# Clearing a stage's semaphores in the next stage, choosing the second layer's experts inside its attention, and handing expert numbers to ScalarE

### What is the reference?

```
x = x + gate(group_norm(x))                 # layer 0, two spatial and channel gates
x = self_attention(x)                       # layer 1, 8 heads, every image by itself
t = tokens(x)
t = t + windowed_attention(ln(t))           # layer 2, causal window of 64
t = t + experts2(ln(t))                     # top 2 of 16 experts
t = t + causal_linear_attention(ln(t))      # layer 3
t = t + experts3(ln(t))                     # top 1 of 8 experts
```

```
gate_logits = x @ gate_weight.T                    # 4096 x 16
top_vals, top_idx = jax.lax.top_k(gate_logits, 2)
routing_w = softmax(top_vals)
mask = any(top_idx[:, :, None] == arange(16))      # who chose which expert
h = silu(x @ w1[e].T)                              # for the chosen pairs only
h_mean = sum over the choosers of h / max(count, 1)
out = sum over k of routing_w[k] * (h_mean @ w2[e].T)[top_idx[k]]
```

### Which lines change?

**Semaphores.** `stage` no longer opens the second Block. A new object `signals` keeps the last stage's semaphores allocated, and the next stage's POOL stream clears them: in `attend` 27 behind its memsets, in `expert_sums` 39 behind `cast_constants`, in `mix_means` 28, in `attend_linear` 13 behind its memsets, in `expert_outputs` those of `attend_linear` behind `cast_constants`. The last stage's are not cleared.

**Choosing.** Layer 2's choice is made by `choose_step`, 12 steps for a group of tiles. The groups of tiles 0 to 8, 8 to 16, 16 to 24 and 24 to 28 are chosen by DVE at the ends of `attend`'s slots (one step in each of the slots 104 to 115, 120 to 131 and 136 to 147, two in each of 148 to 153), and tiles 28 to 32 at the start of `expert_sums` (`choose_last`). Layer 3 still chooses all at once.

**Numbering.** `number_tiles` is now ACT's: 16 activations for a chunk, each with one tile's number as an immediate scale, 64 of 128x80 in layer 2 and 32 of 128x40 in layer 3. `numbers` is laid out anew, so that DVE's part of it is contiguous, and PE reads each moving row in two runs.

**Layer 3's expert weights** are issued at the head of SP's stream in `attend_linear`; their own Block is gone.

**The last sum** is now inside `expert_outputs`: SP waits for the scatters and reads `outputs` back, DVE multiplies and adds in one instruction for each tile (32 of 128x128), and PE, ACT and SP go on as before, with four result buffers in place of eight.

```diff
+    def clear(self, pool):
+        for s in self.used:
+            pool.sem_clear(s)
...
         yield sb, sem
-        with nc.Block() as block:
-            @block.gpsimd
-            def _(pool):
-                for s in taken:
-                    pool.sem_clear(s)
+    signals.retire(held, used)
...
+                def choose(s):
+                    for g, tiles in enumerate(GROUPS2[:-1]):
+                        last = g == len(GROUPS2) - 2
+                        i = s - 4 * (IMAGES + tiles.stop // 2 - 1 + 7) - 4 * last
+                        for step in (2 * i, 2 * i + 1) if last else (i,):
+                            if 0 <= step < STEPS:
+                                dve.wait_ge(logits_taken, tiles.stop // 2)
+                                if STEPS * g + step > 0:
+                                    dve.wait_ge(choice_stepped, STEPS * g + step)
+                                choose_step(nc, dve, step, tiles, logits, *choice, consts["index"][:, 0:E2],
+                                            choice_stepped)
...
+                    choose(s)
...
+STEPS = 12
+GROUPS2 = [slice(0, 8), slice(8, 16), slice(16, 24), slice(24, 28), slice(28, 32)]
...
-    numbers = room_too[:, 0:2 * tile_rows].rearrange("p (i t a n) -> p i t a n", i=2, t=CHUNK, a=2)
+    numbers = room_too[:, 0:2 * tile_rows].rearrange("p (i a t n) -> p i a t n", i=2, a=2, t=CHUNK)
...
-    def number_tiles(pool):
+    def number_tiles(act):
         for q in range(CHUNKS):
             at = q % (TILES // CHUNK) * CHUNK
-            pool.wait_ge(tile_hot_ready, q + 1)
-            nc.gpsimd.tensor_tensor(numbers[:, q % 2, :, 1, :], tile_hot[:, q % 2],
-                                    over(number16[:, at:at + CHUNK, None], [128, CHUNK, tiles]), ALU.mult)\
-                .then_inc(tile_numbers, 1)
+            act.wait_ge(tile_hot_ready, q + 1)
+            for j in range(CHUNK):
+                last = nc.scalar.activation(numbers[:, q % 2, 1, j, :], tile_hot[:, q % 2, j, :], ACT.Copy,
+                                            scale=float(at + j))
+            last.then_inc(tile_numbers, 1)
...
-            nc.vector.tensor_scalar(numbers[:, q % 2, :, 0, :], tile_hot[:, q % 2], consts["next"][:, 0:1], None,
+            nc.vector.tensor_scalar(numbers[:, q % 2, 0], tile_hot[:, q % 2], consts["next"][:, 0:1], None,
                                     ALU.mult).then_inc(own_numbers, 1)
...
                 for r in range(BODY):
-                    pool.wait_ge(stored[r], 16 * S3 // BODY)
+                    sp.wait_ge(stored[r], 16 * S3 // BODY)
+                for g in range(8):
+                    sp.dma_start(gathered[:, 4 * g:4 * g + 4, :],
+                                 outputs[512 * g:512 * g + 512, :].rearrange("(a p) c -> p a c", p=128))\
+                        .then_inc(read_back[g], 16)
...
                 for g in range(8):
-                    at = slice(4 * g, 4 * g + 4)
-                    dve.wait_ge(arrived[g], 16)
-                    nc.vector.tensor_tensor(gathered[:, at, :], gathered[:, at, :],
-                                            weight[:, at, None].to_broadcast([128, 4, C]), ALU.mult).then_inc(scaled, 1)
-                    dve.wait_ge(scaled, g + 1)
-                    nc.vector.tensor_tensor(tokens[:, at, :], tokens[:, at, :], gathered[:, at, :],
-                                            ALU.add).then_inc(added, 1)
+                    dve.wait_ge(read_back[g], 16)
+                    for t in range(4 * g, 4 * g + 4):
+                        last = nc.vector.scalar_tensor_tensor(out=tokens[:, t, :], in0=gathered[:, t, :],
+                                                              scalar=weight[:, t:t + 1], in1=tokens[:, t, :],
+                                                              op0=ALU.mult, op1=ALU.add)
+                    last.then_inc(added, 1)
...
-        with nc.Block() as block:
-            @block.sync
-            def _(sp):
+        def load_experts(sp):
...
```

More of the change, by code:

```diff
@@ L876, in _, with attend_linear @@
                             take_logits(n - 6)
-def attend_linear(nc, xf, tokens, rows, table, w, consts, parity, o_bias, gate, logits, ps):
+                    choose(s)
+def attend_linear(nc, xf, tokens, rows, table, load_experts, w, consts, parity, o_bias, gate, logits, ps):
     ident = consts["ident"]
@@ L1366, in ordering @@
     by_expert = [128, experts, TILES]
-    chosen = [sb(f"chosen{k}", wide, BF16) for k in range(taken)]
-    select = sb("select", wide, BF16) if taken > 1 else chosen[0]
+    if choice:
+        chosen, select, top, work = choice
+    else:
+        chosen = [sb("chosen0", wide, BF16)]
+        select, top = chosen[0], sb("top", [128, taken, TILES])
     logits = sb("logits", wide) if bias is not None else given
@@ L1461, in link, with choose_last @@
         dve.wait_ge(chained, link_count[0])
+    def choose_last(dve):
+        for i in range(STEPS):
+            choose_step(nc, dve, i, GROUPS2[-1], given, chosen, select, top, work, consts["index"][:, 0:experts],
+                        chosen_ready)
+            dve.wait_ge(chosen_ready, i + 1)
+        nc.vector.tensor_tensor(first[:], top[:, 1, :], top[:, 0, :], ALU.subtract).then_inc(gap_ready, 1)
     def choose(dve):
-        if bias is not None:
-            link(dve, nc.vector.tensor_tensor(logits[:], given[:], over(bias[:, None, :]), ALU.add))
+        link(dve, nc.vector.tensor_tensor(logits[:], given[:], over(bias[:, None, :]), ALU.add))
@@ L1466, in choose @@
         index = over(consts["index"][:, None, 0:experts])
[L1467 to L1472, removed]
-            picked = nc.vector.tensor_tensor(chosen[k][:], index, over(first[:, :, None]), ALU.is_equal)
-            if taken == 1:
-                picked.then_inc(chosen_ready, 1)
-                dve.wait_ge(chosen_ready, 1)
-            else:
-                link(dve, picked)
-            if k + 1 < taken:
-                link(dve, nc.vector.scalar_tensor_tensor(
-                    out=less[:].rearrange("p t e -> p (t e)"), in0=chosen[k][:].rearrange("p t e -> p (t e)"),
-                    scalar=MASKED, in1=work[:].rearrange("p t e -> p (t e)"), op0=ALU.mult, op1=ALU.add))
-                work = less
@@ L1484, in choose @@
[L1484 to L1489 removed]
+        link(dve, nc.vector.tensor_reduce(out=top[:, 0, :], in_=logits[:], axis=AX.X, op=ALU.max))
@@ L1881, in _ @@
                 down(S3 - 1, BODY - 1)
+                for g in range(8):
+                    pe.wait_ge(added, g + 1)
+                    if g >= 2:
+                        pe.wait_ge(taken, g - 1)
+                    for a in range(4):
+                        mm = nc.tensor.transpose(ps[:, LAST + g % 2, a * 128:(a + 1) * 128], tokens[:, 4 * g + a, :],
+                                                 consts["ident"][:])
+                    mm.then_inc(last_turned, 1)
             @block.scalar
@@ L1888, in _ @@
                 exponential(act)
+                number_tiles(act)
                 take(0, 0)
@@ L1899, in _ @@
                 slot_loop(act, S3, step)
+                for g in range(8):
+                    act.wait_ge(last_turned, g + 1)
+                    if g >= 4:
+                        act.wait_ge(written[g - 4], 16)
+                    nc.scalar.activation(result[:, g % 4, :], ps[:, LAST + g % 2, :], ACT.Copy).then_inc(taken, 1)
             @block.vector
```

161 lines of the change are left out of this document (91 added, 70 removed).

### Where does the old version spend its time?

How to read it: one execution, slowest core, us unless ns; L and a number is a source line. 1 busy time by engine, 2 the same in 40 slices (tenths; PEclk the granted TensorE clock), 3 DMA queues, 4 the chain that set the end, 5 groups by cost and what they waited for, 6 DMA issues and landing times. The chain is left out here.

```text
span 1006.3 us, 21765 instructions
## 1 busy us (share of the span) xinstructions
PE 759.4 (75%) x7877; PEld 582.0 (58%) x7877; DVE 624.5 (62%) x1440; ACT 415.7 (41%) x801; POOL 462.9 (46%) x576
## 2 busy tenths in 40 slices
PE   1256899999999999997537998673988872677753
PEld 1123566767667777775436887532766651666652
DVE  1556467777766666663798887563566656656634
ACT  0145255555555444443304665302766650322321
POOL 0035302222237767767067777003655543677740
PEclk9988599999999999998657999766999995899995
DMA  6900000000000000000001113206000000111115
GB/s 179 304 0 1 1 1 2 2 2 2 2 2 2 13 12 12 18 13 27 1 0 48 51 52 50 11 3 186 8 17 18 17 28 5 38 45 43 43 23 167
DMA packets 35965, 36.47 MB, mean 36 GB/s; under 512 B 4515, under 2 KB 28056, under 8 KB 35876
## 3 DMA queue, kind: packets, MB, share of 16 engines
q1 hardware_dynamic: 30756, 25.29, 8.4%
q0 software_dynamic: 5120, 9.98, 4.8%
HBM read 26.86 MB, written 8.91 MB: 36 GB/s over the span
## 5 line engine op out<-in xcount | busy, mean ns | idle before, releaser
L796 DVE TENSOR_REDUCE attend_negmax<-ps 128x4 f32<-128x1024 f32 (+1 forms) x128 | 139.8, 1092 | 100.5 <-PE ps L536 99.6
L719 ACT ACTIVATE attend_prob<-ps 128x1024 f32<-128x1024 f32 (+1 forms) x128 | 110.5, 864 | 161.8 <-PE ps L553 161.6
L536 PE MATMUL ps<-attend_key,attend_query 32*128 32x256 f32 (+2 forms) x1024 | 130.5, 372 | 10.9 <-DVE attend_negmax L796 9.8
L553 PE MATMUL ps<-attend_query,attend_key 32*128 32x256 f32 (+2 forms) x1024 | 128.0, 345 | 0.0
L536 PEld LDWEIGHTS ps<-attend_key,attend_query 32*128 32x128 f32 x1024 | 82.5, 191 | 53.6 <-issue 48.6
L545 PE MATMUL ps<-attend_maxT,pick 32*128 32x256 f32 (+2 forms) x512 | 100.6, 389 | 0.5 <-ACT attend_prob L719 0.5
L1603 POOL DMA_INDIRECT sums_xs<-table,sums_source x80 | 78.9, 986 | 27.9 <-issue 20.4
L1349 PE MATMUL ps<-sums_xT,sums_own 128*128 128x128 f32 x640 | 86.4, 282 | 0.1
L1349 PEld LDWEIGHTS ps<-sums_xT,sums_own 128*128 128x128 f32 x640 | 80.0, 196 | 1.0 <-issue 0.3
L553 PEld LDWEIGHTS ps<-attend_query,attend_key 32*128 32x128 f32 x1024 | 78.2, 186 | 0.4
L473 POOL TENSOR_SCALAR attend_rstd<-attend_spread 128x2 f32<-128x2 f32 x32 | 7.3, 229 | 148.7 <-DVE attend_spread L846 148.7
(11 more groups left out here) (359 smaller groups left out, 1797.3 us busy)
## 6 DMA issues: line engine op xcount, KB each, us to landing
w<-in_L_ffn_w SPq DMA_DIRECT2D x1, 4096.0 KB, 31.1
table<-rows SPq DMA_DIRECT2D x32, 128.0 KB, 1.8
x<-in_x SPq DMA_DIRECT2D x4, 512.0 KB, 9.0
experts<-in_L_ffn_W SPq DMA_DIRECT2D x1, 2048.0 KB, 9.0
experts<-in_L_ffn_W SPq DMA_DIRECT2D x4, 512.0 KB, 10.0
rows<-outputs SPq DMA_DIRECT2D x8, 256.0 KB, 5.3
out<-last_result SPq DMA_DIRECT2D x8, 256.0 KB, 2.3
sums_xs<-table,sums_source POOLq DMA_INDIRECT x80, 2.6
```

What stands on the lines that cost most here:

```text
L536: return nc.tensor.matmul(ps[:, SCORE + i, at:at + width], query[rows, n % 3, a * 128:(a + 1) * 128], key[rows, n % 3, odd, from_:from_ + ...
L553: return nc.tensor.matmul(ps[:, KEY_SCORE + i, at:at + width], key[rows, n % 3, odd, b * 128:(b + 1) * 128], query[rows, n % 3, from_:from ...
L719: nc.scalar.activation(of_pair(t // 4, t % 4)[:, :, 0:wide], ps[:, KEY_SCORE:KEY_SCORE + 2, 0:wide], ACT.Exp).then_inc(prob_ready, 1)
L796: last = nc.vector.tensor_reduce(out=negmax[:, s // 4 % 2, :, r:r + 2, odd].rearrange("p a r -> p r a"), in_=ps[:, SCORE:SCORE + 2, 0:2 * ...
```

### How long did it take before?

| | |
|---|---|
| runs | 1010.37, 1005.67, 1007.22 us; median 1007.22 us |
| profiled execution | 1008.03 us |
| its span | 1006.3 us, so 1.7 us lie outside the span |
| PE busy | 759.4 us (75% of the span) |
| DVE busy | 624.5 us (62%) |
| POOL busy | 462.9 us (46%) |
| ACT busy | 415.7 us (41%) |
| mean granted TensorE clock | 0.893 |

### What did the forecast say?

PE was taken to bound windowed `attend` (107.09 of 110 us busy), with savings nearly all at seams; 12.4 + 12.3 + 1.4 - 3.0 + 10.1 + 10.2 + 1.5 = 44.9 us off 1008.0 gave 963 us, range 959 to 967.

### What happened to the run time?

The edit saved 4.5% of the run time.

The changed kernel takes 962.34 us (960.04 to 964.07), the kernel before in the same comparison 1007.84 us. The ratio is 0.9546, with an interval of 0.9514 to 0.9579: faster by 45.5 us. The forecast was 963 us. The profiled execution took 964.07 us with a span of 962.3 us, 44.0 us less than before; the sum of the prediction was 44.9 us.

A forecast was written before the change was run, and what follows sets the result against it.

The forecast's parts named there:

- Second barriers: At the stage ends, where everything stops: removing these barriers saves 12.4 us, the longest one being counted elsewhere.
- The experts' Block: Before `attend_linear`: issuing layer 3's expert weights inside the stage hides 13.3 us, less 1.0 for clears, saving 12.3 us.
- The choice: Start of `expert_sums`: count comes 2.8 us sooner, limited by PE's transposes; six steps ending `attend` cost 1.4; net 1.4 us.
- Numbering: Layers 2 and 3: without POOL's op beside it, DVE's TENSOR_SCALAR no longer waits; saves 8.2 and 1.9 us, 10.1 together.
- The end: Last stage: reads start 10.2 us sooner when SP itself waits for scatters; faster sums save 1.5 us more.
- Steps inside `attend`: DVE's choosing steps in `attend`: half of 20 x 0.30 us beside maxima counts, drain steps hidden; costs 3 us (0 to 12).
- clock regained: Rival: behind shorter gaps PE keeps its full clock at the weights' transposes and in `attend_linear`; 5 us, 958 us; chance 0.06.
- slower than before: Rival: choosing makes PE wait in `attend` slots 104 to 153, its clock falls to half; up to 1040 us; chance 0.02.
- the slow numbering: Rival: L1526 is slow for another reason than POOL, or ACT's activations do not overlap; 967.5, up to 973 us; chance 0.14.
- the held-back reads: Rival, at the end: scatters' data count as stored only after POOL's end of Block, saving only 3.2 us; 970 us; chance 0.07.
- the unhidden steps: Rival: choosing steps in `attend` are not hidden and cost 12.2 us in place of 3; 972 us; chance 0.07.
- the clock below 1.00 between 390 and 470 us: Sign of being wrong: PE's granted clock falling below 1.00 in this stretch of `attend`.

The follow-up runs named there:

- e4: Changed kernel with tiles 0 to 16 of layer 2 chosen in `attend`, 16 to 32 in twelve steps starting `expert_sums`; 957.88 us, ratio 0.9518.
- e5: Changed kernel with the second Block (27 clears and its barrier) put back after the gate alone; 961.06 us, ratio 0.9557.
- e6: Changed kernel with the end of a Block put back between the last stage's scatters and the reads; 966.67 us, ratio 0.9599.
- e1: Changed kernel with the tile numbers moved from ACT back to POOL, new contiguous layout kept; 970.73 us, ratio 0.9658.
- e2: Changed kernel with the old layout of `numbers`, numbering still on ACT; 961.55 us, ratio 0.9563.
- e3: Changed kernel with all of layer 2's choice in twelve 512-element steps at the start of `expert_sums`, none in `attend`; 959.75 us, ratio 0.9537.
- e10: The changed kernel itself, unedited, timed again against the kernel before; 960.81 us, ratio 0.9533.
- e8: Changed kernel with e4's edit plus 22 constant transposes keeping PE busy at the end of the gate; 958.18 us, ratio 0.9511.

### Why was the prediction right?

- **Second barriers, 12.4 us.** Seam by seam, from the end of the last work to the start of the next, before and after: gate 2.84 and 0.31, `attend` 3.26 and 0.32 (in e4, without the six steps), `expert_sums` 2.55 and 0.32, `mix_means` 1.44 and 0.27, `attend_linear` 3.14 and 0.27, the end 3.70 and 2.89. That is 12.6 us. As time at the seams the term holds; of the gate's 2.5 us about 2.1 were given back in the mean by the clock at `attend`'s head (e5 and the eight profiles without the barrier; not in e6).
- **The experts' Block, 12.3 us.** The seam lost 14.4 us, 1.2 of it the second barrier's; the clears returned 0.9: 12.3 us.
- **The choice, 1.4 us.** The count came 8.89 - 6.08 = 2.8 us sooner, and PE ends it, as said. The six steps cost 1.7, not 1.4: they come 0.33 us apart, not 0.23. The same steps at the start of `expert_sums` come 0.26 apart. There one wait stands ahead of each, in `attend` two; that this makes the difference was not tested.
- **Numbering, 10.1 us.** 27.03 to 18.85 and 9.90 to 7.90 us: 10.2. The reason (DVE's TENSOR_SCALAR waits until POOL is through) was undone and done alone by e1 and e2. The small activations came at 0.16 us. "VectorE: DVE Perf Modes" of the Trainium skill (The perf-mode tier table) gives four elements a cycle for such an op. The trace agrees: by the estimate of 0.33 us for 1280 elements half of them cost 0.17, and L1588 takes 0.55 us with 1280 and 0.38 with 640, 0.17 apart. The estimate of 2.6 us for the 16 activations, from "ScalarE: Activation LUTs" of the Trainium skill (What ACT_TABLE_LOAD costs), is also what was measured, 2.65.
- **The end, 10.2 and 1.5 us.** 10.2 and 1.5. Of the first, 7.0 are POOL's end of Block (e6).
- **Steps inside `attend`, -3 us: near in size by chance, wrong in kind.** The term that failed is "half of 20 x 0.30": beside maxima the steps cost 0, as the 323.4 us show, and in the drain, taken as hidden, they cost 0.7. What `attend` really lost is the clock: 2.8 us at the head and 1.4 in the drain of the profiled execution, 5.0 us with the steps. Over the eight profiles the head lost 2.1 in the mean, and where the clock held in the drain the loss there was 0.7: 2.8 us, near the 3 that was booked, from other causes. The prediction had the clock only as a gain ("clock regained") and as a breakdown ("slower than before"), not as something that takes back what a shorter seam gives.
- **Sum.** 12.6 + 12.3 + 2.8 - 1.7 + 10.2 + 10.2 + 1.5 = 47.9; less 2.8 and 2.2 in `attend` is 42.9. The span fell by 44.0: the remaining 1.1 us are small differences of both signs in bodies that the change does not touch (gate 0.7, `mix_means` and `expert_outputs` 1.1 less, `attend_linear` 0.9 more), not explained one by one. The gate alone ends between 91.1 and 94.1 us in the profiles without its second barrier. That 44.9 and 44.0 lie within 1 us is thus partly luck: seams, numbering and end were priced right, and the errors in `attend` and in the bodies went opposite ways.

Of the rivals none happened as such. The 0.55 us of L1588 exclude the slow numbering (and e1 and e2 say why), the first read at 945.7 the held-back reads, 323.4 us in both kernels the unhidden steps; a barrier alone costs 0.3 us at most seams, so none stayed. One sign of being wrong did show, the clock below 1.00 between 390 and 470 us; in the profiled execution:

```profile
390.00:470.00 80.00, 75.98 (x1085) 58.50 (x1084) 51.73 (x157) 34.59 (x70) 58.64 (x93) 0.98 0.06 17
```

That is the drain's last few us and not the choosing, since e3, without steps, has 0.97 there, and e10, the changed kernel again, 1.00. The regained clock came the other way round.

### What carries over to other kernels?

A barrier at which every engine stands still is worth its whole length at its seam (12.4 us forecast, 12.6 found); the same held for POOL's own end of Block behind its indirect DMAs, 7.0 us here. When one operation of DVE ends a fixed moment behind one of POOL however early it began, price it as that moment, not by its duration. What a shorter wait gives to a stretch that runs at half clock is to be booked with a question mark. Steps moved under another engine's work were free where that engine was busy nearly all the time (PE beside the maxima), and cost 0.7 us in the drain, where PE waits on a chain through the other engines. Ask too what the move is worth as a whole: here the count could not come sooner than PE's own 6 us of weights, and what it gained was lost again at the end of `attend`.

### What did the runs show of the hardware that was not expected?

- The end of a Block in which POOL had issued indirect DMAs took 7.0 us longer than the data of the last scatter (e6). POOL's DRAIN there lasts 6.6 us before and in e6; at the end of `expert_sums`, where POOL had issued 80 gathers, it lasts 16.2 us before, beside the last work of the other engines. At the ends of the gate, `attend` and `attend_linear`, where POOL issues no DMA, it lasts 0.8 to 1.7 us. What POOL does in that time is not shown.
- Starting `attend` 2.5 us sooner kept its matmuls at half clock for longer by about as much in seven of eight profiles (head 32.9 us in the mean of the eight against 30.8 of two, and 30.9 in e6), and 22 transposes ahead of the seam only moved the fall to behind it (e8). Why is open.
